# Adding the mask of unchosen blocks on VectorE instead of with TensorE products

### Which function is being tuned?

```python
prob = softmax(xf @ w_router + b_router, axis=-1)
_, idx = top_k(prob, TOP_K)                      # TOP_K = 4 of N_BLOCKS = 16
mask = (idx[:, :, None] == arange(N_BLOCKS)[None, None, :]).any(axis=1)
h = relu(einsum('nd,ebd->neb', xf, w1b) + b1b[None])
y = einsum('neb,ebd,ne->nd', h, w2b, mask)
y = y + b2[None, :]
```

### Which lines change?

The masks are written transposed (blocks by tokens, bfloat16, -2^127 where a block is not chosen) to DRAM. GpSimd then reads the row of one block for 512 tokens into all 128 partitions, one transfer after the other, into three mask buffers. VectorE adds the buffer to the staged sum; for the fourth result (21) it takes the sum from PSUM and writes a stage, from which ScalarE now reads. The four mask products and the second addition of result 22 are gone, and with them the wait of product 2 for the preceding pair's result 22 (it waits for result 11, as in the experts' steps).

```diff
+        MARKS = ((0, 11), (0, 12), (0, 22), (1, 11), (0, 21), (1, 12), (1, 22), (1, 21))
+        @block.gpsimd
+        def _(pool):
+            for half in range(2):
+                for g in range(2):
+                    pool.wait_ge(s["leftT_done"], 2 * half + g + 1)
+                    pool.dma_start(dram["shut_rows"][half, g], shutT[SEQ * g:SEQ * g + BLOCKS, :]).then_inc(s["mask_out"], 16)
+                pool.wait_ge(s["mask_out"], 32 * (half + 1))
+                for j in range(FFN_SUBS):
+                    for i, which in MARKS:
...
+                        if k >= MASKS:
+                            pool.wait_ge(s["marked"], k - MASKS + 1)
+                        pool.dma_start(mask[k % MASKS][:], dram["shut_rows"][half, g, FC * j + 2 * i + col].partition_broadcast(P)).then_inc(s["mask_in"], 16)
+                        pool.wait_ge(s["mask_in"], 16 * (k + 1))
...
-                        pe.wait_ge(s["added"], add_count(q - 1, 11 if moe else 22))
-                    mm = product(q, ps_2, A12, B21, True, moe)
-                    if not moe:
...
-                        mm = mask(ps_2, half, 0, sub, 2 * i, False)
-                    mm.then_inc(s["product_done"], 1)
+                        pe.wait_ge(s["added"], add_count(q - 1, 11))
+                    product(q, ps_2, A12, B21, True, True).then_inc(s["product_done"], 1)
...
-                    if not moe:
-                        pe.wait_ge(s["added"], add_count(q, 11))
-                        mask(ps_2, half, 1, sub, 2 * i + 1, True).then_inc(s["m22"], 1)
...
                 def hidden21(q):
+                    if not moe:
+                        act.wait_ge(s["marked"], mark_count(q, 21))
+                        hidden(q, 1, 0, stage[3], 3)
+                        return
...
+                def mark(q, which, out, src):
+                    k = mark_count(q, which) - 1
+                    dve.wait_ge(s["mask_in"], 16 * (k + 1))
+                    dve.tensor_tensor(out, src, mask[k % MASKS][:], ALU.add).then_inc(s["marked"], 1)
+                def mark_copied(q, which, copy, at):
+                    if not moe:
+                        dve.wait_ge(s["copied"], copy_count(q, copy))
+                        mark(q, which, stage[at], stage[at])
+                def mark_fourth(q):
+                    if not moe:
+                        dve.wait_ge(s["product_done"], product_count(q, 4))
+                        dve.wait_ge(s["hid_done"], hidden_count(q - 1, 1, 0))
+                        mark(q, 21, stage[3], chain_bank(q)[:])
                 def add_first(q):
+                    mark_copied(q, 11, 1, 0)
...
                 def add_fourth(q):
+                    mark_copied(q, 22, 5, 2)
...
                 add_first(q1)
                 hidden_lo(q1, 0, 0, 0)
+                mark_fourth(q0)
                 add_second(q1)
...
                 up_sum_lo(q0 + 2)
+                mark_fourth(q1)
                 norm_slot(3)
```

More of the change, by code:

```diff
@@ L1095, in feed_forwards @@
         x, ident, mean_var = keep["x"], keep["ident"], keep["mean_var"]
+        MASKS = 3
         A11, S1, A12, S2, S4, S3, A22 = range(7)
@@ L1126, in feed_forwards @@
         soft = fr.sbuf("soft", [P, 2, HALF_TILES])
-        shut_in = fr.sbuf("shut_in", [P, GROUPS, BLOCKS])
-        shut = fr.sbuf("shut", [P, GROUPS * BLOCKS], BF16)
-        left_outT = [fr.sbuf(f"left_outT{h}", [P, GROUP], BF16) for h in range(2)]
+        mask = [fr.sbuf(f"mask{i}", [P, GROUP], BF16) for i in range(MASKS)]
         block_no = fr.sbuf("block_no", [P, BLOCKS])
@@ L1135, in feed_forwards @@
         chosen = fr.sbuf("chosen", [P, TILES_PER_GROUP, BLOCKS, TOP_K])
+        shutT = chosen[:].rearrange("p t b k -> p (t b k)").bitcast(BF16)
         ps_up = [fr.psum(f"ps_up{i}") for i in range(4)]
@@ L1142, in feed_forwards @@
                  "xn_done xT_ps h_raw_done logit_ps logit_done soft_step exp_done share_done top_done out_left left_ps "
-                 "leftT_done shut_done t_step up_plain_hi up_sums up_sum_hi up_split down_hi_done down_split "
-                 "op_sum op_hi op_lo product_done m22 copied added half22 hid_hi_done hid_done "
+                 "leftT_done mask_out mask_in marked t_step up_plain_hi up_sums up_sum_hi up_split down_hi_done down_split "
+                 "op_sum op_hi op_lo product_done copied added hid_hi_done hid_done "
                  "down_done acc_done x_out").split()
@@ L1158, in feed_forwards @@
         closes = [n + 1 in first_of for n in range(steps)]
-        SMALL = 5
+        SMALL = 4
         leads = {n: [] for n in range(steps)}
@@ L1199, in add_count, with mark_count @@
             return 3 * q + (11, 12, 22).index(which) + 1
+        MARKS = ((0, 11), (0, 12), (0, 22), (1, 11), (0, 21), (1, 12), (1, 22), (1, 21))
+        def mark_count(q, which):
+            return len(MARKS) * (q // 2 - MOE_STEPS) + MARKS.index((q % 2, which)) + 1
         def hidden_count(q, g, col):
@@ L1218, in _ @@
             for t, name in ((up_bias, "up_bias"), (w_router, "w_router"),
-                            (shut_in, "shut"), (block_no, "block_no")):
+                            (block_no, "block_no")):
                 sp.dma_start(t[:], dram[name]).then_inc(s["small_in"], 16)
@@ L1268, in _ @@
             sp.wait_ge(s["x_out"], 16 * (2 + HALF_TILES // 2))
+        @block.gpsimd
[7 more added lines that the diff above has]
+                    for i, which in MARKS:
+                        k = len(MARKS) * (FFN_SUBS * half + j) + MARKS.index((i, which))
+                        g, col = {11: (0, 0), 12: (0, 1), 21: (1, 0), 22: (1, 1)}[which]
+                        if k >= MASKS:
+                            pool.wait_ge(s["marked"], k - MASKS + 1)
+                        pool.dma_start(mask[k % MASKS][:], dram["shut_rows"][half, g, FC * j + 2 * i + col].partition_broadcast(P)).then_inc(s["mask_in"], 16)
+                        pool.wait_ge(s["mask_in"], 16 * (k + 1))
         @block.tensor
@@ L1290, in left_transposed @@
             def left_transposed(half, g):
-                pe.wait_ge(s["out_left"], 2 * half + g + 1)
+                pe.wait_ge(s["out_left"], 2 * half + 2)
                 if half + g:
@@ L1303, in product @@
                 return mm
-            def mask(bank, half, g, sub, f, first):
-                at = BLOCKS * (2 * half + g) + FC * (sub - MOE_SUBS) + f
-                return pe.matmul(bank[:], shut[:, at:at + 1].to_broadcast([P, P]), left_outT[half][:], start=first, stop=True, skip_group_check=bank is not ps_2)
             def operand(n, i, o):
@@ L1341, in up_middle @@
                     if q:
-                        pe.wait_ge(s["added"], add_count(q - 1, 11 if moe else 22))
-                    mm = product(q, ps_2, A12, B21, True, moe)
-                    if not moe:
-                        if not i and opens[n]:
-                            pe.wait_ge(s["shut_done"], 1)
-                            pe.wait_ge(s["leftT_done"], 2 * half + 2)
-                        mm = mask(ps_2, half, 0, sub, 2 * i, False)
-                    mm.then_inc(s["product_done"], 1)
+                        pe.wait_ge(s["added"], add_count(q - 1, 11))
+                    product(q, ps_2, A12, B21, True, True).then_inc(s["product_done"], 1)
                     operand(n, i, S2)
@@ L1357, in up_end @@
                     pe.wait_ge(s["copied"], copy_count(q, 5))
-                    mm = product(q, ps_5, S4, B22, False, moe)
-                    if not moe:
-                        mm = mask(ps_5, half, 0, sub, 2 * i + 1, False)
-                    mm.then_inc(s["product_done"], 1)
+                    product(q, ps_5, S4, B22, False, True).then_inc(s["product_done"], 1)
                     operand(n, i, S3)
@@ L1372, in up_fourth @@
                     pe.wait_ge(s["added"], add_count(q, 22))
[L1373 to L1376, removed]
+                    product(q, chain_bank(q), A22, T4, False, True).then_inc(s["product_done"], 1)
                 def down(u, fs):
@@ L1482, in left_transposed @@
             def left_transposed(half, g):
-                at = SEQ * (2 * half + g)
+                at = SEQ * g
                 act.wait_ge(s["left_ps"], 2 * half + g + 1)
-                act.activation(left_outT[half][at:at + BLOCKS, :], ps_lead[0:BLOCKS, :], copy).then_inc(s["leftT_done"], 1)
+                act.activation(shutT[at:at + BLOCKS, :], ps_lead[0:BLOCKS, :], copy, scale=SHUT).then_inc(s["leftT_done"], 1)
             def step(n):
@@ L1590, in _ @@
             act.wait_ge(s["small_in"], 16 * SMALL)
-            act.activation(shut[:], shut_in[:].rearrange("p g b -> p (g b)"), copy).then_inc(s["shut_done"], 1)
             router_exp(0)
@@ L1678, in softmax @@
                     dve.wait_ge(s["share_done"], p + 1)
+                    if p > 2:
+                        dve.wait_ge(s["mask_out"], 32 * (p - 2))
                     for g in range(2):
@@ L1739, in add_first @@
+                def mark_fourth(q):
```

(18 more changed lines are left out.)

### What does the profiler show before the change?

The page is one execution under the profiler, slowest core; times in us unless marked ns, Lnnn a source line. Parts: engine busy times, 40 slices in busy tenths (PEclk is TensorE's granted clock), DMA queues, the critical chain, the costliest instruction groups (busy, mean ns, idle before and its releaser), DMA issues.

```text
span 2492.2 us, 35150 instructions
## 1 busy us (share of the span) xinstructions
PE 2363.4 (95%) x13326; PEld 1939.1 (78%) x13344; DVE 1661.3 (67%) x2662; ACT 1103.0 (44%) x1683; POOL 51.9 (2%) x29
## 2 busy tenths in 40 slices
PE   5999869898985999999999999999999999999999
PEld 3766668888874888888888888888888888777777
DVE  6666577777865756666657587666576666857764
ACT  3333343333325545453635464535354535445452
POOL 0000010010100000000000000000000000000000
PEclk8999979999996999999999999999999999999999
DMA  9776320000002111111111111111111111111211
GB/s 363 285 277 260 144 73 10 10 18 10 10 35 83 60 60 55 55 58 54 57 53 60 51 51 55 52 45 54 51 55 52 51 55 59 44 47 51 81 39 43
DMA packets 49252, 188.44 MB, mean 76 GB/s; under 512 B 7248, under 2 KB 7504, under 8 KB 45008
## 3 DMA queue, kind: packets, MB, share of 16 engines
q1 hardware_dynamic: 49104, 186.36, 21.1%
HBM read 177.95 MB, written 8.39 MB: 75 GB/s over the span
## 4 chain that ended last, share of the span: by engine, by line
PE 65%; DVE 3%; ACT 1%; issue 1%; DMA 0%; SPq 0%; ACTq 0%; DVEq 0%
PE ff_ps_down L83 11%; PE ff_ps_down L85 11%; PE ff_ps_down L84 11%; PE ff_ps_up L83 10%; PE ff_ps_up L85 10%; PE ff_ps_up L84 10%; PE ff_ps_lead L1287 1%; DVE ff_stats L1634 0%; PE ff_ps_lead L1279 0%; PE ff_ps_up L1307 0%; ACT ff_h_raw L1462 0%; PE ff_ps_up L1287 0%; DVE r_lo L1706 0%; DMA ff_stage<-x_scratch 0%; DVE x_res L1777 0%
## 5 line engine op out<-in xcount | busy, mean ns | idle before, releaser
L83 PE MATMUL ff_ps_up<-r_hi,ff_up_hi 128*128 128x512 f32 x1120 | 449.7, 402 | 14.7 <-ACT ff_stage L1503 13.0
L85 PE MATMUL ff_ps_up<-r_hi,ff_up_lo 128*128 128x512 f32 x1120 | 438.0, 391 | 0.0
L84 PE MATMUL ff_ps_up<-r_lo,ff_up_hi 128*128 128x512 f32 x1120 | 437.5, 391 | 0.0
L83 PE MATMUL ff_ps_down<-ff_down_hi,ff_hid_hi 128*128 128x512 f32 x864 | 339.9, 393 | 0.0
L85 PE MATMUL ff_ps_down<-ff_down_hi,ff_hid_lo 128*128 128x512 f32 x864 | 336.6, 390 | 0.0
L84 PE MATMUL ff_ps_down<-ff_down_lo,ff_hid_hi 128*128 128x512 f32 x864 | 336.2, 389 | 0.0
L1782 DVE SCALAR_TENSOR_TENSOR x_res<-ff_ps_down,ff_share,x_res 128x512 f32<-128x512 f32 x256 | 191.7, 749 | 187.1 <-PE ff_ps_down L85 184.6
L1763 DVE TENSOR_TENSOR ff_hid_lo<-ff_stage,ff_hid_hi 128x512 fp32r<-128x512 f32 x320 | 220.6, 689 | 138.3 <-ACT ff_stage L1523 136.1
L83 PEld LDWEIGHTS ff_ps_up<-r_hi,ff_up_hi 128*128 128x128 f32 x1120 | 211.7, 189 | 59.9 <-issue 12.4
L85 PEld LDWEIGHTS ff_ps_up<-r_hi,ff_up_lo 128*128 128x128 f32 x1120 | 211.0, 188 | 44.9
L84 PEld LDWEIGHTS ff_ps_up<-r_lo,ff_up_hi 128*128 128x128 f32 x1120 | 211.3, 189 | 42.5
(11 more groups left out here) (272 smaller groups left out, 4268.6 us busy)
## 6 DMA issues: line engine op xcount, KB each, us to landing
passing<-up_w SPq DMA_DIRECT2D x80, 512.0 KB, 3.6
passing<-down_w SPq DMA_DIRECT2D x80, 512.0 KB, 3.7
xa_ctxT<-ctxT SPq DMA_DIRECT2D x16, 2056.0 KB, 7.9
passing<-ctxN SPq DMA_DIRECT2D x8, 2048.0 KB, 13.0
xa_ctxN<-ctxN SPq DMA_DIRECT2D x8, 2048.0 KB, 13.0
passing<-attn_w SPq DMA_DIRECT2D x6, 1024.0 KB, 5.2
x_res<-x SPq DMA_DIRECT2D x4, 1024.0 KB, 12.0
xa_ctxR<-ctxR SPq DMA_DIRECT2D x64, 64.0 KB, 11.4
```

The costliest lines, as they stand in the source:

```text
L83: pe.matmul(out, w_hi, m_hi, start=first, stop=False, skip_group_check=resumed)
L84: pe.matmul(out, w_hi, m_lo, start=False, stop=False, skip_group_check=resumed)
L85: return pe.matmul(out, w_lo, m_hi, start=False, stop=last, skip_group_check=resumed)
```

### How long did it take before?

| what | us |
|---|---|
| median of 3 runs (2491.72 to 2493.01) | 2492.99 |
| profiled execution, its own time | 2494.09 |
| its span | 2492.2 |
| TensorE matmuls busy over the span | 2363.4 (95%) |
| VectorE busy | 1661.3 (67%) |
| ScalarE busy | 1103.0 (44%) |
| GpSimd busy | 51.9 (2%) |
| between 2400 and 2440 us: TensorE, VectorE, ScalarE busy | 40.00, 24.17, 19.17 |

### What was expected?

The prediction took TensorE as the limit in the last eight feed-forward steps: 14.7 us of mask products saved less 3.6 us of new waiting gives 11 us, so 2482 us was expected, between 2477 and 2494 us.

### Did it help?

New time over old: 1.0040, so close to no change.

| | before | after |
|---|---|---|
| median of 10 runs, us | 2491.78 (2489.21 to 2497.82) | 2501.36 (2499.21 to 2503.93) |
| span of the profiled execution, us | 2492.2 | 2502.1 |
| TensorE, VectorE, ScalarE, GpSimd busy, us | 2363.4, 1661.3, 1103.0, 51.9 | 2352.8, 1690.6, 1104.6, 88.6 |

The ratio is 1.0040, with a 95% interval of 1.0032 to 1.0049: the kernel became slower by about 10 us, where 11 us less were forecast.

The account below looks back on a forecast made before the run.

Parts of the forecast that it names:

- Masks hold 64 slots of 0.23 us on TensorE, 14.7 us on the path: Sparse layer: four mask products removed in each of 16 pairs, each holding 0.23 us of TensorE, save 14.7 us.
- VectorE has 15 us free in every 40, so most of the new 33 us is hidden: Last eight feed-forward steps: 48 net additions of 0.69 us, 33 us, fit mostly into VectorE's free time.
- The 24.17 of 40 us: VectorE's busy time between 2400 and 2440 us, where TensorE was busy 40.00 of 40 us.
- 3.6 us of waiting in all, by one chain of mask, addition and copy: Odd pair's first addition and fourth product delay TensorE 0.3 to 0.6 us in each of 8 steps, about 3.6 us.
- the copy with 1.37 us of slack: ScalarE's copy ended at 2418.64, TensorE needed it at 2420.01; 0.7 us mask delay and 0.7 us earlier TensorE use that up.
- The mask transfers should just keep up: Eight mask rows a step, one after the other, take 33 us of a 42 us step; three buffers run ahead.
- the 4.1 us of the transfer that the prediction took as its measure: Landing time of the nearest transfer, a broadcast of twice the size, used to estimate eight mask transfers at 33 us.
- The way to the other side that was named: GpSimd transfers take 6 us or more; TensorE loses some 3 us a step, ending near 2506 us; slower overall: 0.16.
- 11 us of gain, 2477 to 2494 us: Whole kernel: 14.7 us saved less 3.6 us waiting, expected 2482 us; faster by over 0.2% with chance 0.72.

### Why was the prediction wrong?

The main cause: the mask additions stand on VectorE in front of work that TensorE waits for, and in several steps VectorE had no time left there. With only three mask rows read, so that no addition waits for a transfer, cutting the additions from 512 to 16 columns took 16.9 us from the stretch of the sparse layer (365.73 to 348.85 us). That is more than all that the missing mask products gave, 16.1 us (357.67 to 341.58 us when the kernel before runs without its masks and without the second addition of result 22). Of the 16.9 us, 10.6 lie in the first, fourth and fifth of the layer's eight steps, 2.7 in the second and third, 3.6 in the sixth and seventh, and nothing in the last.

- **Masks hold 64 slots of 0.23 us on TensorE, 14.7 us on the path: right.** Left out altogether, together with the second additions, they gave 16.1 us of trace; the measured time fell by 0.76% (0.55% to 0.98%).
- **VectorE has 15 us free in every 40, so most of the new 33 us is hidden: this is the step that failed.** The 24.17 of 40 us came from one plain stretch. Before the change VectorE was busy 36.42 of 42.59 us in the first sparse step and 40.31 of 46.13 in the fourth, which also make operands, statistics and the top-k. In the second it was busy only 30.72 of 47.59, but 24.21 of the 26 us from 2160 to 2186, around that step's start. Compared with the kernel without masks, the change added about 5 us of VectorE work to each step. The first grew by 5.6, the second by 4.2, the fourth by 5.7 and the fifth by 7.7 us (3.6 of them late masks). The third grew by 1.0, the sixth and seventh by 1.9 and 1.6, the last by nothing. So even plain steps, with some 18 us of VectorE's time free, lost more than was forecast: free time does not hide work that TensorE's next product waits for.
- **3.6 us of waiting in all, by one chain of mask, addition and copy: the chain was there, the size was wrong.** In a plain step the copy with 1.37 us of slack did become a wait, of 0.23 us. A second wait of 0.52 us, for the addition to the rows of x, was not forecast. The loss against the kernel without masks was 27.75 us (369.33 - 341.58), not 3.6. It splits into 16.9 for the additions' length, 3.6 for late masks and 7.3 for what stayed with short additions and no late transfers. Of these 7.3, about 1.6 are a lower clock of TensorE in the second step (48.16 us at a mean of 0.96, against 46.56 at 1.00 with all transfers); the rest was not tested singly, so its cause stays open.
- **The mask transfers should just keep up: right but for one.** They landed in 3.3 us at the median, close to the 4.1 us of the transfer that the prediction took as its measure. One took 7.2 us, behind 2 MB of output that is stored at the start of the fifth step. With that store issued later the fifth step fell from 46.92 to 43.32 us.
- **The way to the other side that was named** was slow transfers, with VectorE waiting for masks in a crowded first half of each step, 2506 us. The time did end on that side, but not that way: with only three transfers left, seven of the eight steps kept their length to 0.03 us. The crowding was enough, with every transfer but one in time.
- **11 us of gain, 2477 to 2494 us.** The sum is 16.1 us won and 27.75 us lost: 11.7 us longer by the trace, 9.6 by the medians.

The Trainium skill's "VectorE: DVE Perf Modes", section "The TRN2 errata", puts an fp32 addition of two tensors at (N + 151) / 0.96 ns, 691 ns for 512 columns. The traces agree: the mask additions, one operand of which is bfloat16, took 685 ns on average. For 16 columns the same formula gives an estimate of 174 ns; 170 were measured.

### What carries over to other kernels?

Free time on an engine is read from the stretch in which it is scarcest, not from a plain step or the whole span. One row per step is the least, and the start of a step can be full where the step as a whole is not. With the same eight mask additions in every step, their length cost 3.6 us in the first step and nothing in the last. Nor is free time enough: new work that stands in front of an operation for which the busiest engine waits shows even where the engine that takes it over idles later, 1.9 and 1.6 us in the plain steps here. In this kernel the start of a step that comes behind operands, statistics or a top-k was the worst place for it. When an experiment takes one limit away and gains less than expected, look for the next limit behind it, as the masks' spacing of 3.4 to 3.8 us stood behind VectorE's time here.

### What did the runs show of the hardware?

An addition that waits for the mask addition just before it on VectorE starts 0.82 us after it (2182.47 and 2183.29); an instruction that waits for nothing starts 0.60 us after the same kind of addition (2183.29 and 2183.89). So an in-place mask with its addition right behind it costs 0.82 us of VectorE, not its 0.69. The Trainium skill's "VectorE: DVE Perf Modes", section "The DRAIN you can't avoid", says of a chain of eight tensor copies that a semaphore after each costs nothing extra. Here the addition that waits on one cost 0.22 us more, and for this kernel the measurement decides.

TensorE's granted clock also fell for a while behind some of its waits. These are windows of 5 us of the changed kernel (length, TensorE busy, granted clock, DMA share, GB/s), from a stretch in which TensorE waited to the one behind it:

```profile
2185.00:2190.00 5.00, 2.64 (x11) 1.00 0.76 203
2190.00:2195.00 5.00, 4.53 (x19) 0.74 0.15 33
2195.00:2200.00 5.00, 5.00 (x24) 0.92 0.13 26
...
2345.00:2350.00 5.00, 1.44 (x6) 0.94 0.16 33
2350.00:2355.00 5.00, 5.00 (x17) 0.72 0.27 52
```

These are means over both of its levels: from 2193 to 2195 and from 2350 to 2352 us the granted clock was 0.50, the lower level (1.2 GHz, where 1.00 is 2.4), and matmuls started 0.43 us apart in place of 0.23. Without masks the second step, where the first of these lies, kept a clock of 1.00.

What a fall costs depends on where it lies. With additions of 16 columns and only three mask rows read, the second step took 48.16 us with such a fall in it; with all transfers and no fall it took 46.56. In the fifth step of the changed kernel there were two, around 2331 and 2351 us, and they cost nothing that the trace shows. Until the late masks VectorE's rows there lie within 0.03 us of those of the kernel with three transfers and full additions, which kept 1.00 in that step; behind the late masks they lie 3.6 us later, and still do at the step's end. Nor does a wait settle whether the clock falls: a wait of TensorE of 2.08 us stands at the start of the fifth step in both of these traces, and the clock fell in one of them.
